# Five first transfers, Z's matrices first; a product in the wait at the loop; gates turned one expert earlier

## The chip, the cores and the metric

The kernel runs on the 8 cores of one Trainium2 chip. Every core works alone: no data goes from one to another. The time of a run is the device time of the slowest core, in microseconds (us). The kernel before took 226.69 us in the median of 3 runs (226.49 to 226.74).

## What is computed

Two rows of a batch, 1024 positions each of 256 features, go through two layers:

```python
# layer 0: a gated recurrence over the 1024 positions, then 14 experts, top 2
z = sigmoid(x_t @ W_z + h @ U_z + video @ C_z + b_z)
r = sigmoid(x_t @ W_r + h @ U_r + video @ C_r + b_r)
hh = tanh(x_t @ W + (r * h) @ U + video @ C + b)
h = (1 - z) * h + z * hh
probs = softmax(h @ gate_w.T);  w = top2(probs) / sum(top2(probs))
out_e = gelu(h @ w1[e] + b1[e]) @ w2[e] + b2[e]
x = x + clip(h + sum_e w_e * out_e, -100, 100)
# layer 1: weights of a mix scaled by cond and normed by row, then a feed-forward
# block with ternary weights and activations rounded to 8 bits, and x added
```

## The kernel before

Each core computes 256 of the 2048 positions of the output: every fourth one of its batch row. The recurrence is needed for all 1024 positions, though, and each core solves it as a whole, by passes over four blocks of 256 positions (`BL`, `NBL`). A pass takes the states of the pass before for `h` in the gates, so that the gates of a block are matrix products, and what is left is a linear scan along the block, one instruction of VectorE (L975, L1080). A "step" n is one block of one pass.

*The head.* The first transfers (SP, L249) bring x and the matrices of the input. ScalarE turns them into float16 (L665 `wx_hi`, L667 and L683 `x_hi`), TensorE multiplies them (L336). What the low half of the float16 loses is kept in `wx_lo` and `x_lo`, made by VectorE (`low_w` L921, `low_x` L903). The bias of a gate is video @ C + b: `condition` on VectorE (L930, L932) forms rows, TensorE sums them over the partitions with a product with ones (L418, `p_cond`), and `bias` on VectorE (L912 to L917) adds b and scales. Only then can ScalarE take the gates of step 0: L673 for z, L679 for the candidate, L688 for r's input.

*The rough passes.* Steps 4 to 15, in float16 with the high halves alone: products on TensorE, sigmoid and tanh on ScalarE (L697, L701, L705), q, `taken` and the scan on VectorE.

*The loop.* A loop whose body is passed once here. Its first four steps (16 to 19, `exact_r`, `exact_u`, `exact_z`) use high and low halves. A gate's sum is `project` (12 matmuls of x's projections) and two `products` of four matmuls on the states. The first states come from the rough scans by way of ScalarE (`first_states`, L764, semaphore `first_h`). Then eight steps carry only the change of the states (`delta_*`).

*The experts.* For expert e TensorE does `up(e, half)` (12 matmuls each) and `down(e)` (24 matmuls), two experts apart: down(0), up(2), down(1), up(3), down(2) and so on. ScalarE does the gelu (L818), the high half of the hidden values (L823) and of the weights (`high`, L808); VectorE the low halves (`hidden_low` L1220, `low` L1224) and the sum over the experts (`accumulate`, L1286), which needs the gates. VectorE computes the gates in a chain of small instructions that ends at L1253. TensorE turns them (`turn_gates`, L562), ScalarE copies them (L848), and TensorE multiplies them with the experts' output biases (`base`, L575) onto the states; VectorE copies that into `acc` (L1302) before anything is accumulated. `down(e)` uses one of two regions, so it waits for the accumulates of expert e - 2 (`acc_made`).

Each engine works strictly in the order in which the code is written; semaphores join them. The number of a wait is the count that the semaphore must have reached. SP issues all large transfers; they are worked off in the order of issue by the same 16 transfer engines.

## Time and profile before

| | us |
|---|---|
| median of the runs | 226.69 |
| the profiled execution | 226.72 |
| its span, slowest core (core 1) | 225.2 |
| spans of the other cores | 222.1 to 224.3 |
| head and rough passes, core 1 (to the loop's table load) | 55.3 |
| the loop, core 1 (55.32 to 121.66) | 66.3 |
| TensorE busy, core 1 | 187.3 (83%) |
| VectorE busy | 186.1 (83%) |
| ScalarE busy | 168.6 (75%) |

The span goes from the first instruction of a core to its last. A profile row of the timeline gives start, duration, engine, line, operation, what it writes and reads, the number of instructions merged, and in brackets the idle time of the engine ahead of it with what ended it. "PE" is TensorE, "DVE" VectorE, "ACT" ScalarE, "SP" the engine that issues the transfers. TensorE's clock has two levels, 1.2 and 2.4 GHz. The ends of matmuls are modelled, so starts are the safer numbers. The trace is of one execution.

### The profile page before, as it was taken

The page shows a single profiled execution, that of the slowest core. Times are in us where ns is not written, and L with a number is a line of the kernel's source. Part 1 is how long each engine was busy: PE and PEld are TensorE (multiplying, and loading weights), DVE is VectorE, ACT ScalarE, POOL GpSimd, SP SyncE. Part 2 cuts the span into 40 slices and gives each one's busy share as a digit, 9 for nine tenths or more (in the row PEclk, how much of TensorE's full clock was granted, in tenths as well). Part 3 has the DMA queues.
Part 4 walks back from the last instruction along what each step waited for, and adds up shares of the span by engine and source line. Part 5 has one row for each costly group of instructions (what it writes and reads, how often), then busy time and mean ns, then how long its engine had stood idle before and what let it go on. Part 6 is the DMA issues. An engine that isn't in the chain of part 4 may idle for free.

```text
span 225.2 us, 4594 instructions; the slowest of 8 cores (222.1 to 225.2 us)
## 1 busy us (share of the span) xinstructions
PE 187.3 (83%) x1409; PEld 141.8 (63%) x1409; DVE 186.1 (83%) x357; ACT 168.6 (75%) x312; POOL 9.0 (4%) x26
## 2 busy tenths in 40 slices
PE   0186789997899996777846999699999999998873
PEld 0064466665788873434425788588888888885332
DVE  0369979999968899999995575979999999867593
ACT  2348878887889888777673987959999979876651
POOL 7000000000000000000001204000000000000000
PEclk9999999999999999999985699999999999999999
DMA  4999980000088000000000799653510000000001
GB/s 117 283 304 351 342 298 22 0 4 0 3 234 325 4 1 0 0 3 0 0 0 0 236 284 370 237 186 109 210 63 0 0 3 0 4 0 1 0 3 47
DMA packets 4515, 22.77 MB, mean 101 GB/s; under 512 B 894, under 2 KB 1292, under 8 KB 2316
## 3 DMA queue, kind: packets, MB, share of 16 engines
q1 hardware_dynamic: 4348, 22.47, 30.2%
q8 instruction: 12, 0.20, 0.3%
q14 instruction: 11, 0.09, 0.1%
q10 hardware_dynamic: 144, 0.01, 0.0%
HBM read 22.21 MB, written 0.26 MB: 100 GB/s over the span
## 4 chain that ended last, share of the span: by engine, by line
PE 55%; DVE 18%; issue 13%; ACT 8%; DMA 3%; DVEq 1%; ACTq 0%
PE bank L336 17%; PE bank L523 16%; PE bank L537 10%; PE bank L542 5%; PE bank L331 3%; DVE room L1080 3%; DMA head<-in_first 3%; DVE room L1159 2%; DVE room L1092 2%; DVE room L1347 1%; DVE w_split_sb L1224 1%; DVE room L1286 1%; DVE main L1341 1%; ACT keep L673 1%; ACT room L679 1%
## 5 line engine op out<-in xcount | busy, mean ns | idle before, releaser
L336 PE MATMUL bank<-parts 128*128 128x256 f16 x192 | 28.9, 308 | 13.8 <-ACT parts L667 9.9
L717 ACT ACTIVATE room<-bank,vb_act 128x256 f32<-128x256 f32 x72 | 30.2, 477 | 10.9 <-PE bank L336 10.4
L523 PE MATMUL bank<-hT_hi,w_split_sb 128*128 128x256 f16 x224 | 35.6, 284 | 0.0
L336 PEld LDWEIGHTS bank<-parts 128*128 128x128 f16 x192 | 20.7, 111 | 18.8 <-issue 14.9
L818 ACT ACTIVATE room<-bank,b_sb 128x256 f32<-128x256 f32 x56 | 23.1, 466 | 7.6 <-PE bank L523 6.2
L537 PE MATMUL bank<-w_split_sb,room 128*128 128x256 f16 x208 | 24.8, 272 | 1.9 <-DVE room L1286 1.9
L331 PE MATMUL bank<-pre,ident_in 128*128 128x512 f16 x72 | 23.6, 382 | 2.2 <-DVE room L1092 2.2
L523 PEld LDWEIGHTS bank<-hT_hi,w_split_sb 128*128 128x128 f16 x224 | 22.8, 103 | 3.8 <-issue 0.5
L336 PE MATMUL bank<-room,parts 128*128 128x256 f16 x144 | 21.5, 272 | 3.3 <-DVE room L1165 3.3
L336 PE MATMUL bank<-state,parts 128*128 128x256 f16 x160 | 22.8, 273 | 0.8 <-ACT state L764 0.8
L537 PEld LDWEIGHTS bank<-w_split_sb,room 128*128 128x128 f16 x208 | 20.1, 98 | 4.7 <-issue 2.2
L523 PE MATMUL bank<-hT_lo,w_split_sb 128*128 128x256 f16 x112 | 22.4, 283 | 0.0
L336 PEld LDWEIGHTS bank<-room,parts 128*128 128x128 f16 x144 | 13.4, 97 | 13.0 <-issue 6.9
L1220 DVE TENSOR_TENSOR room<-room 128x1024 f16<-128x1024 f32 x13 | 15.8, 1219 | 6.3 <-ACT room L823 6.1
L1224 DVE SCALAR_TENSOR_TENSOR w_split_sb<-main,w_split_sb 128x1024 f16<-128x1024 f32 x16 | 19.1, 1216 | 0.4 <-ACT w_split_sb L808 0.2
L336 PEld LDWEIGHTS bank<-state,parts 128*128 128x128 f16 x160 | 15.6, 98 | 5.7 <-issue 1.3
L823 ACT ACTIVATE room<-room 128x512 f16<-128x512 f32 x26 | 16.4, 631 | 2.7 <-ACT room L818 0.4
L808 ACT ACTIVATE w_split_sb<-main 128x1024 f16<-128x1024 f32 x16 | 16.3, 1041 | 0.0
L975 DVE TENSOR_TENSOR_SCAN state<-keep,taken 128x515 f16<-128x515 f16 x12 | 14.7, 1226 | 0.0
L1080 DVE TENSOR_TENSOR_SCAN room<-room 128x515 f32<-128x515 f32 x12 | 14.7, 1222 | 0.0
L1286 DVE SCALAR_TENSOR_TENSOR room<-bank,room 128x256 f32<-128x256 f32 x28 | 12.2, 474 | 2.1 <-PE bank L542 1.9
L542 PE MATMUL bank<-w_split_sb,room 128*128 128x256 f16 x104 | 13.5, 273 | 0.0
(200 smaller groups left out, 320.6 us busy)
## 6 DMA issues: line engine op xcount, KB each, us to landing
main<-in_w SPq DMA_DIRECT2D x10, 1024.0 KB, 12.3
head<-in_w SPq DMA_DIRECT2D x4, 1024.0 KB, 8.2
head<-in_first SPq DMA_DIRECT2D x2, 768.0 KB, 9.8
head<-in_first SPq DMA_DIRECT2D x2, 512.0 KB, 9.6
pre<-in_wgT SPq DMA_DIRECT2D x1, 1024.0 KB, 13.4
pre<-in_wuT SPq DMA_DIRECT2D x1, 1024.0 KB, 14.0
pre<-in_wdT SPq DMA_DIRECT2D x1, 1024.0 KB, 17.2
head<-in_uw SPq DMA_DIRECT2D x1, 768.0 KB, 13.0
```

Of the source, the lines that this page charges most:

```text
L331: mm(sums(gt, n)[:], weights[:], pre[:, part, gt, n % NBL], start=(part == pieces[0]), stop=True, skip_group_check=True)
L336: last = mm(sum_m(gt, n, m), weights[:, gt, k, m * P:(m + 1) * P], values[:, k], start=(first and k + m == 0), stop=True, skip_group_check ...
L523: last = mm(p_up[e % 2][half][:, f % 2 * TOK:(f % 2 + 1) * TOK], w1_part(e, part)[:, k, f * P:(f + 1) * P], states[:, k], start=(i + k == ...
L537: mm(p_dn(e, t), hid_hi[:, e % 2, f, t * P:(t + 1) * P], w2_part(e, part)[:, f], start=(t + part + f == 0), stop=True, skip_group_check=True)
L542: last = mm(p_dn(e, t), hid_lo[:, e % 2, f, t * P:(t + 1) * P], w2_part(e, 0)[:, f], start=False, stop=True, skip_group_check=True)
L717: last = A(values[:, n % of, m], sum_m(gt, n, m), ACT.Tanh, bias=vb_act[:, gt * KD + m:gt * KD + m + 1], scale=0.5 / SUM_SCALE)
L808: A(w_part(e, which, 0), w_raw(e, which), ACT.Copy, scale=W_SCALE).then_inc(s["hi_made"], 1)
L818: A(hid[:, f], p_up[e % 2][half][:, f % 2 * TOK:(f % 2 + 1) * TOK], ACT.Gelu, bias=b1_sb[:, e, f:f + 1], scale=1.0 / PRE_SCALE).then_inc(s ...
L823: A(hid_hi[:, e % 2, 2 * half:2 * half + 2], hid[:, 2 * half:2 * half + 2], ACT.Copy).then_inc(s["hid32_made"], 1)
L1080: scan_ = V.tensor_tensor_scan(flat(state32[:, n % NBL])[:, 0:SPAN], flat(keep[:, n % 3])[:, 0:SPAN], flat(taken[:, n % 2])[:, 0:SPAN], 0. ...
L1220: V.tensor_tensor(hid_lo[:, e % 2], hid, hid_hi[:, e % 2], ALU.subtract).then_inc(s["hid_made"], 1)
L1224: V.scalar_tensor_tensor(out=w_part(e, which, 1), in0=w_raw(e, which), scalar=W_SCALE, in1=w_part(e, which, 0), op0=ALU.mult, op1=ALU.subt ...
```

## The change

It has three parts.

1. The head of x and the matrices is brought by five transfers of 512 KB in place of four (512, 768, 768, 512). The first holds Z's two matrices, the second x's first block and U's first matrix, the third U's second and R's first, the fourth R's second and x's second block, the fifth the last two blocks. VectorE begins with Z's conditioning; TensorE sums it ahead of its first product; the z gate of step 0 on ScalarE and what VectorE makes of it come ahead of R's weights and U's bias. U's low weights are made just ahead of the loop, and the wait for `zu_in` in the rough steps moves from R to Z.
2. At the loop's first step Z's `project` stands ahead of R's wait for the states. The wait for U's low weights moves into `exact_u`.
3. `turn_gates` is called behind `up(2, 0)` and `base` behind `up(2, 1)`; before, the calls were at expert 1. ScalarE's copy of the gates stands ahead of expert 2's gelu, and VectorE's copy of `base` and the accumulates of expert 0 ahead of `hidden_low(2)`.

```diff
@@ -68,7 +68,7 @@
-        CUTS = (0, 1024, 2560, 4096, 5120)
+        CUTS = (0, 1024, 2048, 3072, 4096, 5120)
         piece = lambda i: cut(head, i * 512, 512).rearrange("p (k e) -> p k e", k=KD)
         wx_raw = {Z_: piece(0), U_: piece(3), R_: piece(5)}
-        cw = {Z_: piece(2), U_: piece(4), R_: piece(6)}
-        x_raw = (piece(1), piece(7), piece(8), piece(9))
+        cw = {Z_: piece(1), U_: piece(4), R_: piece(6)}
+        x_raw = (piece(2), piece(7), piece(8), piece(9))
         uw = cut(head, 10 * 512, 3 * KD * D).rearrange("p (g k e) -> p g k e", g=3, k=KD)
@@ -216,4 +216,4 @@
-        ld_p = [ctx.enter_context(nc.semaphore(f"ld_p{i}")) for i in range(4)]
-        wx_in, cw_in, x_in = {Z_: 0, U_: 1, R_: 2}, {Z_: 1, U_: 1, R_: 2}, (0, 2, 3, 3)
+        ld_p = [ctx.enter_context(nc.semaphore(f"ld_p{i}")) for i in range(5)]
+        wx_in, cw_in, x_in = {Z_: 0, U_: 1, R_: 2}, {Z_: 0, U_: 2, R_: 3}, (1, 3, 4, 4)
         ld_e = [ctx.enter_context(nc.semaphore(f"ld_e{e}")) for e in range(NE)]
@@ -247,3 +247,3 @@
         def _(sp):
-            for i in range(4):
+            for i in range(5):
                 sp.dma_start(head[:, CUTS[i]:CUTS[i + 1]], a[f"first{i}"]).then_inc(ld_p[i], 16)
@@ -351,3 +351,2 @@
                 pe.wait_ge(s["r_in"], min(n - 1, NBL))
-                pe.wait_ge(s["zu_in"], min(n - 1, NBL))
                 inject(R_, n, ident_in)
@@ -357,2 +356,4 @@
             def rough_z(n):
+                pe.wait_ge(s["zu_in"], min(n - 1, NBL))
                 inject(Z_, n, ident_in)
@@ -375,2 +376,5 @@
                 project(R_, n)
+                if n == FIRST:
+                    project(Z_, n)
                 pe.wait_ge(s["first_h"], n - FIRST + 1)
@@ -381,4 +385,5 @@
             def exact_z(n):
-                bank_free(Z_, n)
-                project(Z_, n)
+                if n > FIRST:
+                    bank_free(Z_, n)
+                    project(Z_, n)
                 products(Z_, n, u_hi, before(n))
@@ -389,2 +394,3 @@
                 bank_free(U_, n)
+                pe.wait_ge(s["w_lo_made"], 3)
                 project(U_, n)
@@ -423,2 +429,4 @@
             for n in range(NBL):
+                if n == 0:
+                    condition(Z_)
                 pe.wait_ge(s["x_hi_made"], n + 1)
@@ -434,3 +442,3 @@
                     products(gt, n, wx_hi, x_hi[:, n], first=True).then_inc(s[name], 1)
-                    if n == 0:
+                    if n == 0 and gt != Z_:
                         condition(gt)
@@ -446,3 +454,4 @@
-            pe.wait_ge(s["w_lo_made"], 3)
+            pe.wait_ge(s["w_lo_made"], 2)
             def logits(t):
@@ -593,10 +602,10 @@
                     weight_sums()
-                if e == 1:
-                    turn_gates()
                 if e + 2 < NE:
                     up(e + 2, 0)
-                if e == 1:
-                    base()
+                if e == 0:
+                    turn_gates()
                 if e + 2 < NE:
                     up(e + 2, 1)
+                if e == 0:
+                    base()
@@ -661,2 +670,8 @@
+            def first_z(n):
+                act.wait_ge(s["z_pre"], n + 1)
+                for m in range(KD):
+                    last = A(keep16[:, n % 3, m, 1:BL + 1], sum_m(Z_, n, m), ACT.Sigmoid, bias=vb_keep[:, m:m + 1], scale=-1.0 / SUM_SCALE)
+                last.then_inc(s["zg_s"], 1)
@@ -666,10 +681,11 @@
                 if i == 0:
+                    act.wait_ge(ld_p[x_in[0]], 16)
                     A(x_hi[:, 0], x_raw[0], ACT.Copy, scale=X_SCALE).then_inc(s["x_hi_made"], 1)
-            for n in range(NBL):
-                if n == 0:
+                if i == 1:
                     act.wait_ge(s["vb_made"], 1)
-                act.wait_ge(s["z_pre"], n + 1)
-                for m in range(KD):
-                    last = A(keep16[:, n % 3, m, 1:BL + 1], sum_m(Z_, n, m), ACT.Sigmoid, bias=vb_keep[:, m:m + 1], scale=-1.0 / SUM_SCALE)
-                last.then_inc(s["zg_s"], 1)
+                    first_z(0)
+            for n in range(NBL):
+                if n:
+                    first_z(n)
                 if n == 0:
@@ -843,7 +859,6 @@
+            act.wait_ge(s["gateT_made"], 1)
+            A(gateT, p_small[0:NE, P:P + TOK], ACT.Copy).then_inc(s["gateT_copied"], 1)
             for e in range(2, NE):
                 hidden(e)
-                if e == 2:
-                    act.wait_ge(s["gateT_made"], 1)
-                    A(gateT, p_small[0:NE, P:P + TOK], ACT.Copy).then_inc(s["gateT_copied"], 1)
                 if e < NE - 1:
@@ -934,10 +949,2 @@
-            low_w(0, Z_)
-            low_x(0)
-            condition(0, Z_)
-            condition(1, U_)
-            bias(0, Z_)
-            bias(1, U_)
-            condition(2, R_)
-            dve.wait_ge(s["edges_made"], 9)
@@ -989,6 +996,18 @@
+            condition(0, Z_)
+            low_w(0, Z_)
+            bias(0, Z_)
+            low_x(0)
+            condition(1, U_)
+            dve.wait_ge(s["vb_made"], 1)
+            rough_zs(0)
+            enter(Z_, 0)
+            bias(1, U_)
+            condition(2, R_)
             dve.wait_ge(s["vb_made"], 2)
+            dve.wait_ge(s["edges_made"], 9)
             for n in range(NBL):
-                rough_zs(n)
-                enter(Z_, n)
+                if n:
+                    rough_zs(n)
+                    enter(Z_, n)
                 dve.wait_ge(s["cand_s"], n + 1)
@@ -1009,3 +1028,2 @@
                     masked_sum()
-                    low_w(1, U_)
                 if n == 1:
@@ -1046,2 +1064,3 @@
             low_x(3)
+            low_w(1, U_)
@@ -1293,2 +1312,6 @@
+            dve.wait_ge(s["base_made"], 1)
+            V.tensor_copy(acc.rearrange("p n d -> p (n d)"), p_base[:, 0:NT * D]).then_inc(s["base_taken"], 1)
+            dve.wait_ge(s["base_taken"], 1)
+            accumulate(0)
             for e in range(1, NE):
@@ -1299,7 +1322,2 @@
                     low(e + 3, 0)
-                if e == 1:
-                    dve.wait_ge(s["base_made"], 1)
-                    V.tensor_copy(acc.rearrange("p n d -> p (n d)"), p_base[:, 0:NT * D]).then_inc(s["base_taken"], 1)
-                    dve.wait_ge(s["base_taken"], 1)
-                    accumulate(0)
                 accumulate(e)
@@ -1423,6 +1441,7 @@
             **shared,
-            "first0": lay(np.concatenate((wz, xs[0]), 1)),
-            "first1": lay(np.concatenate((cz, wh, ch), 1)),
-            "first2": lay(np.concatenate((wr, cr, xs[1]), 1)),
-            "first3": lay(np.concatenate((xs[2], xs[3]), 1)),
+            "first0": lay(np.concatenate((wz, cz), 1)),
+            "first1": lay(np.concatenate((xs[0], wh), 1)),
+            "first2": lay(np.concatenate((ch, wr), 1)),
+            "first3": lay(np.concatenate((cr, xs[1]), 1)),
+            "first4": lay(np.concatenate((xs[2], xs[3]), 1)),
             "small": lay(np.concatenate((cond[b].reshape(KD, P).T, bias, real), 1)),
```

VectorE in the head, from its first work on data, before (`head` is what the first transfers bring, `parts` the float16 halves, `pre` the inputs of the gates, `ld_p` the transfers' semaphores):

```order
L921 SCALAR_TENSOR_TENSOR parts<-head,parts 128x512 [waits ld_c,wx_hi_made]
L903 SCALAR_TENSOR_TENSOR parts<-head,parts 128x512 [waits x_hi_made]
L930 TENSOR_SCALAR cond_rows<-head,small 128x256 [waits ld_p1]
L932 SCALAR_TENSOR_TENSOR cond_rows<-head,small,cond_rows 128x256 [waits cond_first]
L930 TENSOR_SCALAR cond_rows<-head,small 128x256 [waits ld_p1]
L932 SCALAR_TENSOR_TENSOR cond_rows<-head,small,cond_rows 128x256 [waits cond_first]
L912 TENSOR_TENSOR vb<-bank6,small 128x2 [waits cond_made]
L915 TENSOR_SCALAR vb_keep<-vb 128x2 [waits vb_chain]
L916 TENSOR_SCALAR vb_act<-vb 128x2
L917 TENSOR_SCALAR vb_in<-vb 128x2
L912 TENSOR_TENSOR vb<-bank7,small 128x2 [waits cond_made]
L916 TENSOR_SCALAR vb_act<-vb 128x2 [waits vb_chain]
```

VectorE at the same place now:

```order
L945 TENSOR_SCALAR cond_rows<-head,small 128x256 [waits ld_c,ld_p0]
L947 SCALAR_TENSOR_TENSOR cond_rows<-head,small,cond_rows 128x256 [waits cond_first]
L936 SCALAR_TENSOR_TENSOR parts<-head,parts 128x512 [waits wx_hi_made]
L927 TENSOR_TENSOR vb<-bank6,small 128x2 [waits cond_made]
L930 TENSOR_SCALAR vb_keep<-vb 128x2 [waits vb_chain]
L931 TENSOR_SCALAR vb_act<-vb 128x2
L932 TENSOR_SCALAR vb_in<-vb 128x2
L918 SCALAR_TENSOR_TENSOR parts<-head,parts 128x512 [waits x_hi_made]
L945 TENSOR_SCALAR cond_rows<-head,small 128x256 [waits ld_p2]
L947 SCALAR_TENSOR_TENSOR cond_rows<-head,small,cond_rows 128x256 [waits cond_first]
L989 TENSOR_SCALAR room<-keep16 128x2x256 [waits vb_made,zg_s]
L992 SCALAR_TENSOR_TENSOR pre<-bank2,vb_in 128x512
```

Z's conditioning is now ahead of its low weights and waits for the first transfer; U's, two rows in front of the first bias before, stands behind x's low half, and the scaling of z (L989) and Z's entry (L992) are ahead of U's bias.

TensorE from the loop's first instruction, before (bank0 is R's sum, bank2 Z's):

```order
L336 MATMUL bank0<-parts 128x256 [waits hT_low,hT_made]
L336 MATMUL bank0<-parts 128x256 x7
L336 MATMUL bank0<-parts 128x256 [waits x_lo_made]
L336 MATMUL bank0<-parts 128x256 x3
L336 MATMUL bank0<-state16,parts 128x256 [waits first_h]
L336 MATMUL bank0<-state16,parts 128x256 x3
L336 MATMUL bank0<-state16,parts 128x256 [waits u_lo_made]
L336 MATMUL bank0<-state16,parts 128x256 x3
L336 MATMUL bank2<-parts 128x256 x8
L336 MATMUL bank2<-parts 128x256 [waits x_lo_made]
L336 MATMUL bank2<-parts 128x256 x3
```

TensorE at the same place now:

```order
L336 MATMUL bank0<-parts 128x256 [waits hT_low,hT_made]
L336 MATMUL bank0<-parts 128x256 x7
L336 MATMUL bank0<-parts 128x256 [waits x_lo_made]
L336 MATMUL bank0<-parts 128x256 x3
L336 MATMUL bank2<-parts 128x256 x8
L336 MATMUL bank2<-parts 128x256 [waits x_lo_made]
L336 MATMUL bank2<-parts 128x256 x3
L336 MATMUL bank0<-state16,parts 128x256 [waits first_h]
L336 MATMUL bank0<-state16,parts 128x256 x3
L336 MATMUL bank0<-state16,parts 128x256 [waits u_lo_made]
L336 MATMUL bank0<-state16,parts 128x256 x3
```

Z's twelve matmuls on `parts` stand between R's twelve and R's wait for `first_h`.

TensorE in the experts, before, from the second half of down(1) to `base` (bank5 is down(1), bank2 and bank3 up(3)):

```order
L542 MATMUL bank5<-w_split_sb,room 128x256 [waits hid_made]
L542 MATMUL bank5<-w_split_sb,room 128x256 x7
L562 MATMUL bank6<-ident,room 14x128 [waits gate_made]
L562 MATMUL bank6<-ident,room 14x128
L523 MATMUL bank2<-hT_hi,w_split_sb 128x256 [waits lo_made,hid32_made]
L523 MATMUL bank2<-hT_hi,w_split_sb 128x256 x3
L523 MATMUL bank2<-hT_lo,w_split_sb 128x256 x2
L523 MATMUL bank2<-hT_hi,w_split_sb 128x256 x4
L523 MATMUL bank2<-hT_lo,w_split_sb 128x256 x2
L575 MATMUL bank7<-b2_sb,room 128x256 [waits gateT_copied]
L575 MATMUL bank7<-b2_sb,room 128x256
L523 MATMUL bank3<-hT_hi,w_split_sb 128x256 [waits hid32_made]
```

TensorE now, from the end of up(2, 0) (bank0) to down(1):

```order
L532 MATMUL bank0<-hT_hi,w_split_sb 128x256 x4
L532 MATMUL bank0<-hT_lo,w_split_sb 128x256 x2
L571 MATMUL bank6<-ident,room 14x128 [waits gate_made]
L571 MATMUL bank6<-ident,room 14x128
L532 MATMUL bank1<-hT_hi,w_split_sb 128x256 [waits hid32_made]
L532 MATMUL bank1<-hT_hi,w_split_sb 128x256 x3
L532 MATMUL bank1<-hT_lo,w_split_sb 128x256 x2
L532 MATMUL bank1<-hT_hi,w_split_sb 128x256 x4
L532 MATMUL bank1<-hT_lo,w_split_sb 128x256 x2
L584 MATMUL bank7<-b2_sb,room 128x256 [waits gateT_copied]
L584 MATMUL bank7<-b2_sb,room 128x256
L546 MATMUL bank5<-w_split_sb,room 128x256 [waits hid32_made]
```

The transposes and `base` enclose up(2, 1) (bank1), ahead of down(1), where they enclosed up(3, 0) behind it.

## Rows read from the trace of the kernel before

**Rows 1.** Spans of the cores: us, mean granted clock; core 1.

```profile
core 1: 225.2 us, clock 0.977
```

**Rows 2.** Timeline of core 1, head: start us, us, engine, line, what [idle before].

```profile
8.51 0.63 ACT L665 ACTIVATE parts<-head 128x512 f16<-128x512 f32 x1 [5.45 <-DMA head<-in_first]
...
10.37 0.63 ACT L665 ACTIVATE parts<-head 128x512 f16<-128x512 f32 x1 [0.70 <-DMA head<-in_first]
10.47 0.35 DVE L930 TENSOR_SCALAR cond_rows<-head,small 128x256 f32<-128x256 f32 x1
...
11.56 0.98 PE L418 MATMUL bank<-ones,cond_rows 128*128 128x1 f32 x4 [0.63 <-DVE cond_rows L932]
...
12.95 0.63 ACT L665 ACTIVATE parts<-head 128x512 f16<-128x512 f32 x1 [1.95 <-DMA head<-in_first]
...
13.21 0.85 PE L418 MATMUL bank<-ones,cond_rows 128*128 128x1 f32 x4
...
14.17 0.16 DVE L912 TENSOR_TENSOR vb<-bank,small 128x2 f32<-128x2 f32 x1 [0.95 <-PE bank L418]
...
14.58 0.35 DVE L930 TENSOR_SCALAR cond_rows<-head,small 128x256 f32<-128x256 f32 x1
...
16.90 0.16 DVE L912 TENSOR_TENSOR vb<-bank,small 128x2 f32<-128x2 f32 x1
...
17.94 0.84 ACT L688 ACTIVATE pre<-bank,vb_in 128x256 f16<-128x256 f32 x2 [1.76 <-DVE vb_in L917]
...
25.23 2.72 PE L336 MATMUL bank<-parts 128*128 128x256 f16 x12 [1.39 <-ACT parts L683]
```

**Rows 3.** Chain of work that ended last, core 1: start us, us, what.

```profile
57.48 22.90 PE bank L336 x208
```

**Rows 4.** Timeline of core 1, first experts.

```profile
133.40 0.60 PE L523 MATMUL bank<-hT_hi,w_split_sb 128*128 128x256 f16 x4
...
133.88 0.19 DVE L1253 TENSOR_TENSOR room<-room 128x28 f32<-128x28 f32 x1
...
135.91 0.84 ACT L818 ACTIVATE room<-bank,b_sb 128x256 f32<-128x256 f32 x2 [0.84 <-DVE room L1220]
...
138.63 0.38 PE L562 MATMUL bank<-ident,room 128*14 128x128 f32 x2
...
139.10 1.23 DVE L1220 TENSOR_TENSOR room<-room 128x1024 f16<-128x1024 f32 x1 [2.20 <-ACT room L823]
...
140.25 1.13 PE L575 MATMUL bank<-b_sb,room 14*128 14x256 f32 x4
...
144.70 1.91 PE L537 MATMUL bank<-w_split_sb,room 128*128 128x256 f16 x16 [1.91 <-DVE room L1286]
```

**Rows 5.** Timeline of core 6, head.

```profile
10.32 0.63 ACT L665 ACTIVATE parts<-head 128x512 f16<-128x512 f32 x1 [2.03 <-DMA head<-in_first]
...
12.63 0.63 ACT L665 ACTIVATE parts<-head 128x512 f16<-128x512 f32 x1 [1.68 <-DMA head<-in_first]
...
17.81 0.84 ACT L688 ACTIVATE pre<-bank,vb_in 128x256 f16<-128x256 f32 x2 [1.75 <-DVE vb_in L917]
```

**Rows 6.** Transfers by line, core 1: size, us from issue to landing.

```profile
small<-in_small ACTq DMA_DIRECT2D x1, 5.5 KB, 7.6
```

**Rows 7.** Core 1, 9 to 14 us: busy us by engine, clock, DMA share, GB/s.

```profile
9.00:14.00 5.00, 3.45 (x17) 2.72 (x18) 3.26 (x10) 2.34 (x6) 0.00 (x0) 1.00 0.98 325
```

**Rows 8.** Timeline of core 1, start of the loop.

```profile
55.22 1.47 PE L336 MATMUL bank<-parts 128*128 128x256 f16 x12 [0.62 <-PEq L466]
...
57.48 1.03 PE L336 MATMUL bank<-state,parts 128*128 128x256 f16 x8 [0.79 <-ACT state L764]
...
60.64 0.69 DVE L1141 SCALAR_TENSOR_TENSOR rh_kept<-room,state 128x512 f16<-128x512 f32 x1
...
64.03 1.04 PE L336 MATMUL bank<-rh_kept,parts 128*128 128x256 f16 x8
...
67.35 0.84 ACT L717 ACTIVATE room<-bank,vb_act 128x256 f32<-128x256 f32 x2 [0.81 <-PE bank L336]
```

8 lines of the change are left out of this document (4 added, 4 removed).

## The prediction, made before the changed kernel had run

> **What bounds the kernel now.** I read the spans of the cores first, then the chain of work that ended last, then the timeline of the slowest core in three places: the head (8 to 26 us), the start of the loop (55 to 68 us) and the first experts (133 to 150 us). Core 1 is the slowest [rows 1]; its profiled execution took 226.72 us, 1.5 us more than its span of 225.2, and the median of the runs shown is 226.69, so a sum against 226.72 needs no correction.
>
> The reader is to see three different limits. In the head the path is a chain of hand-overs: ScalarE's first r input (L688) starts at 17.94 after 1.76 us of idle, released by the third bias on VectorE [rows 2]. From there ScalarE has work without a break for some 7 us, so what moves that start moves what follows. From 57.48 TensorE alone is the chain for 22.90 us and 208 matmuls [rows 3]. In the experts TensorE works through 24 matmuls after 24 except in one place, 1.91 us of idle at 144.70 [rows 4].
>
> **The first transfers.** The four transfers land at 8.51, 10.37 and 12.95 by ScalarE's waits for them on core 1 [rows 2], the last later. Now there are five of 512 KB: Z's two matrices, then x's first block with U's first, then U's second with R's first, then the rest. Linear between the old landings (the second old piece is 768 KB, and 512 of it are the second new one): new second at 8.51 + 2/3 x 1.86 = 9.75, third at 10.37 + 1/3 x 2.58 = 11.23, fourth where the old third landed, 12.95.
>
> The chain from there, in steps read from [rows 2]: a conditioning on VectorE (L930) to its matmul on TensorE (L418) takes 11.56 - 10.47 = 1.09; the matmul to the bias L912 takes 0.96 (13.21 to 14.17), or about 1.1 when all four matmuls are cold and counted (0.98 plus the hand-over); the bias to the next conditioning 0.41 (14.17 to 14.58); again 1.09 to L418; then 1.1 to the third bias, and 1.04 from it to L688 (16.90 to 17.94). In the kernel before two conditionings stood in front of the first bias, which waited for the second transfer; its whole chain is 17.94 - 10.37 = 7.57 on core 1, and 17.81 - 10.32 = 7.49 on core 6 [rows 2, 5], so it hangs on the second landing. Now it hangs on the third: 1.09 + 0.96 + 0.41 + 1.09 + 1.1 + 1.04 = 5.7 behind it. On core 6: 10.32 + 1/3 x 2.31 = 11.09, plus 5.7 = 16.8, against 17.81: 1.0 us gained. Core 1 is different, since its first piece lands late. Z's conditioning now starts the whole VectorE queue, and it also needs the small tensor, issued at 1.06 and 7.6 us on its way [rows 6]: 8.7. Then L418 at 9.8, the bias at 10.85, x's low part at 11.35, U's conditioning at 11.95 rather than 11.25, and 5.7 more gives 17.65: 0.3 gained. TensorE's Z product (x's block lands at 9.75, converted by 10.4) stands behind Z's conditioning matmuls until 10.75 and ends at 11.8, so ScalarE's first gate at 11.9 is earlier than the 13.5 of before and binds nothing. VectorE's z scaling and Z's entry are moved ahead of U's bias (12.7 to 13.5), into its wait for TensorE. I take 0.4 us for the slowest core, near its own 0.3; the ends are 1.0 (core 6's pattern) and -0.6 (below).
>
> The piece that speaks against this is the fifth transfer. In core 1's row for 9 to 14 us the transfer engines are busy 0.98 of the time at 325 GB/s [rows 7]: the pieces queue on full engines, and one more issue of about 0.63 us on SP stands ahead of no transfer that anything waits for early. By the Trainium skill, "DMA: Bandwidth & Descriptors", section "Bandwidth", transfers should be batched to 1 MiB or more to get 75% of the peak, with 64 KB at 32% and 1 MB at 78%; an estimate by its table makes 512 KB pieces some 7% slower than 768 KB ones, some 0.7 us later at the fourth landing. The page's rule is about a transfer by itself, and here the trace shows the engines full with several in flight. From rows the bound is this: the third new piece cannot well land later than the third old one, which holds twice its bytes behind the second (12.95): 12.95 + 5.7 = 18.6, so -0.6.
>
> U's low weights (L921, 0.69) leave VectorE's queue in the first block. I cost that at nothing: in the head VectorE waits for ScalarE, not the other way round. R's rough product no longer waits for `zu_in`: nothing too, for what follows waits for the scan on VectorE.
>
> **The start of the loop.** TensorE projects R (12 matmuls) from 55.22, and takes up R's state products at 57.48 [rows 8]. A matmul of the chain behind it takes 22.90 / 208 = 0.110 us [rows 3], and 0.109 where several stand in a row (1.47 for twelve, of which 0.27 is the last one's modelled length: 1.20 / 11). So the twelve take 1.31 and leave 57.48 - 55.22 - 1.31 = 0.95 unused. Z's projection, 12 matmuls, is 1.31 and now stands there: R's products start at 57.84, 0.36 later than before, and Z's end 0.95 earlier. All TensorE's work behind it comes 0.95 earlier if the others follow. They nearly don't: ScalarE's gates of R start 0.36 later, its next operations are back to back, and Z's gate is only 0.1 earlier. But ScalarE idles 0.81 before Z's second gate (67.35) [rows 8], which takes that up, and what VectorE waits for there comes from ScalarE. VectorE also gets U's low weights (0.6 net) just before `rh_kept` at 60.64: it becomes 61.25, ready at 61.95, and TensorE needs it at 64.03 - 0.95 = 63.08 [rows 8]. U's projection waits for those weights themselves: ready at about 61.4, asked for at 62.72 - 0.95 = 61.77. Cover 0.35 us. What is queued behind that wait is TensorE's whole stream. Value 0.95; ends 0 and 0.95.
>
> **The gates.** Before, the transposes (L562) stood behind down(1), and `base` (L575, 1.06 us to the next) inside up(3). VectorE's copy of `base` and the two accumulates of expert 0 therefore came behind two 1.2 us weight splits, and down(2) waited for them until 144.70 [rows 4]. The gates were made at 133.88 + 0.19 = 134.07, though [rows 4]. Now TensorE does up(2, first half) 133.40 to 134.71, transposes (0.22) with the gates 0.6 us old, second half to 136.24, `base` to 137.30, down(1) (24 x 0.109 = 2.62) to 139.92, up(3) to 142.54. The same work in another order, so it arrives at down(2) at about 142.6 and not at 144.70: 2.1 us, if nothing it waits for is later. ScalarE copies the gates at 135.2 to 135.6, in an idle stretch of 0.84 that ends at 135.91 [rows 4], so `base` at 136.24 doesn't wait. VectorE's weight split ends at about 136.9, and it stands idle for 2.20 until 139.10 [rows 4]. Now the copy of `base` comes at 137.4, accumulates at 138.3 and 138.7, hidden_low(2) at 139.15 against 139.10. The moved work (0.87 + 0.82 = 1.7) fills the idle stretch. Its next split waits for ScalarE, which is 0.56 earlier as the gates' copy is gone from there; it runs 140.3 to 141.5, and down(2) may start: 1.1 us of cover. Behind it an expert is 48 matmuls, 5.24 us; VectorE's next inputs come from TensorE and ScalarE and are 2.1 earlier with them, so its waits stay as long as they are. Value 2.1; ends 1.0 and 2.2.
>
> **The sum.** 0.4 + 0.95 + 2.1 = 3.45: 226.72 - 3.45 = 223.3 us.
>
> **Rivals.** What a measurement of this kernel can tell from no change is about 0.2%, 0.45 us.
> 1. *The loop is bound by ScalarE and VectorE, and Z's product was hidden.* For: ScalarE is only 0.1 ahead for one block. Against: TensorE is the whole chain for 22.90 us [rows 3]. Then 226.72 - 2.5 = 224.2.
> 2. *VectorE takes over at down(2).* For: copy and accumulates now stand ahead of hidden_low(2), and a late gates' copy holds `base`, which holds down(1) and all behind. Against: 1.1 us of cover. With half of the term gone, 224.4; with ScalarE's copy falling behind the hidden values of expert 2 too, 225.
> 3. *The pieces land late or in another order,* so that head gives -0.6 instead of 0.4: 224.3. The table of the Trainium skill cited above points here.
> 4. *Slower: TensorE falls to its lower level in the rough blocks.* Its pace at 25.23 is 12 matmuls in 2.72 [rows 2], the pace of 1.2 GHz, against 1.47 in the loop [rows 8]: (2.72 - 1.47) / 12 = 0.104 more for each. A rough block is twelve of these and three injections of twice the columns, 18 units, and at 0.213 a unit 3.8 us of TensorE where a block now lasts 2.2 (twelve of them from about 28 to 55.22): +1.6 each. The head has fewer back-to-back matmuls than before, so the rise could come later; from the third cold block on the change loses (two make 3.2). With three cold, 223.3 + 4.8 = 228.1. Against: TensorE's work in blocks 1 to 3 is unchanged.
> 5. *It does not do what it says:* the loop's wait moves to U's low weights and the gates' to VectorE: 226.6.
>
> **Chances.** Forecast (223.3, its own range 222.2 to 223.9) 0.63; rival 1 0.09; rival 2 0.10; rival 3 0.12; rival 4 0.03; rival 5 0.03. Faster by over 0.2% 0.94, within 0.2% 0.03, slower 0.03. The range goes from head 1.0, with another 0.5 if the slowest core's third block is not cold (226.72 - 4.55 = 222.1) up to 224.5, which takes in rivals 1 and 3 and the better part of 2.
>
> **What the profile after would show.** L688's successor at 17.65 or earlier on the slowest core, and a copy of x's block waiting for a landing near 9.75; 24 matmuls together from 55.22 less the head's gain with no idle before R's state products, and the loop 0.95 shorter; the transposes inside up(2), no idle before down(2), and the sum from the gates to the end 2.1 shorter. Wrong would be: TensorE idle on VectorE's splits at down(2) or at U's first projection, or a third piece at 12 us or later.

## The result and the profile after

The changed kernel took 223.3 us in the median of 4 runs (223.09 to 223.63), the kernel before 226.59 beside it (226.21 to 226.74). The ratio is 0.9848, 95% interval 0.9831 to 0.9864. In some executions of any kernel here the cores of one die show a lower granted clock and take some per cent longer; they are left out of the medians and ratios below. The forecast was 223.3, and its steps were read against one execution of 223.22 us, whose slowest core is core 1 again.

Spans by core, the changed kernel (against 225.2 in [rows 1]):

```profile
core 1: 221.7 us, clock 0.985
```

Core 1 is 3.5 us shorter. I cut its span at four marks that both kernels have: ScalarE's table load ahead of the loop (L770, now L786), the one behind it (L826, now L842), and TensorE's two mix products (L607, now L616).

| stage, core 1 | before | after | difference | forecast |
|---|---|---|---|---|
| start to the loop | 55.32 | 54.63 | -0.69 | -0.4 |
| the loop | 66.34 | 65.40 | -0.94 | -0.95 |
| experts, to the first mix product | 82.87 | 80.64 | -2.23 | -2.1 |
| first to second mix product | 1.35 | 1.70 | +0.35 | 0 |

What follows the second mix product takes 19.3 in both. The sum is right to a tenth, though two of its terms were not: the head gave 0.3 more than forecast, and the last stage lost 0.35 that no step had. That the two cancel is luck.

Timeline of the head, core 1 of the changed kernel (start, duration, engine, line, operation, tiles, count, idle time ahead and what ended it), which answers to [rows 2]:

```profile
7.14 0.35 DVE L945 TENSOR_SCALAR cond_rows<-head,small 128x256 f32<-128x256 f32 x1 [5.71 <-DMA small<-in_small]
...
9.85 0.63 ACT L683 ACTIVATE parts<-head 128x512 f16<-128x512 f32 x1 [2.36 <-DMA head<-in_first]
...
10.58 0.69 DVE L918 SCALAR_TENSOR_TENSOR parts<-head,parts 128x512 f16<-128x512 f32 x1 [0.68 <-ACT parts L683]
...
11.19 0.35 DVE L945 TENSOR_SCALAR cond_rows<-head,small 128x256 f32<-128x256 f32 x1
...
16.18 0.16 DVE L927 TENSOR_TENSOR vb<-bank,small 128x2 f32<-128x2 f32 x1 [0.22 <-PE bank L424]
16.86 0.17 DVE L931 TENSOR_SCALAR vb_act<-vb 128x2 f32<-128x2 f32 x1 [0.52 <-DVE vb L927]
16.94 0.16 DVE L932 TENSOR_SCALAR vb_in<-vb 128x2 f32<-128x2 f32 x1
```

The r input (L704, before L688) starts at 17.25 and not at 17.94. x's block comes at 9.85 (forecast 9.75). U's conditioning (L945 at 11.19) has no wait of its own: it stands behind x's low part, which ScalarE's copy of that block released, so on this core the chain hangs on the second piece, but only just: the third lands at 11.04. On core 6 it hangs on the third, as forecast:

```profile
11.21 0.35 DVE L945 TENSOR_SCALAR cond_rows<-head,small 128x256 f32<-128x256 f32 x1 [0.35 <-DMA head<-in_first]
...
13.81 0.35 DVE L945 TENSOR_SCALAR cond_rows<-head,small 128x256 f32<-128x256 f32 x1
...
17.06 0.84 ACT L704 ACTIVATE pre<-bank,vb_in 128x256 f16<-128x256 f32 x2 [1.65 <-DVE vb_in L932]
```

That is 5.85 from U's conditioning to the r input, and 5.84 to 5.86 on cores 0, 2, 4 and 5 too. The forecast was 5.7, and 16.8 on this core. On cores 3 and 7 the chain hangs on the fourth piece, with R's second matrix, which no step of the forecast had bind. Core 3:

```profile
12.67 0.35 DVE L945 TENSOR_SCALAR cond_rows<-head,small 128x256 f32<-128x256 f32 x1 [0.77 <-DMA head<-in_first]
```

There the r input comes 6.71 behind U's conditioning, on core 7 6.07.

The loop's start, core 1 (before: [rows 8]), and the first experts (before: [rows 4]):

```profile
54.53 2.78 PE L336 MATMUL bank<-parts 128*128 128x256 f16 x24 [0.61 <-PEq L475]
...
57.15 1.91 PE L336 MATMUL bank<-state,parts 128*128 128x256 f16 x16
...
60.55 0.68 DVE L1160 SCALAR_TENSOR_TENSOR rh_kept<-room,state 128x512 f16<-128x512 f32 x1
...
62.39 0.82 PE L336 MATMUL bank<-rh_kept,parts 128*128 128x256 f16 x6
...
132.85 0.38 PE L571 MATMUL bank<-ident,room 128*14 128x128 f32 x2
...
134.47 1.13 PE L584 MATMUL bank<-b_sb,room 14*128 14x256 f32 x4
...
135.71 0.69 DVE L1314 COPY room<-bank 128x512 f32<-128x512 f32 x1 [0.66 <-PE bank L584]
136.58 0.88 DVE L1305 SCALAR_TENSOR_TENSOR room<-bank,room 128x256 f32<-128x256 f32 x2 [0.18 <-DVE room L1314]
...
137.37 1.22 DVE L1239 TENSOR_TENSOR room<-room 128x1024 f16<-128x1024 f32 x1
...
138.50 2.36 DVE L1243 SCALAR_TENSOR_TENSOR w_split_sb<-main,w_split_sb 128x1024 f16<-128x1024 f32 x2
...
140.78 1.91 PE L546 MATMUL bank<-w_split_sb,room 128*128 128x256 f16 x16
```

24 projections run together and the state products follow with no idle time; the 1.91 us of idle ahead of down(2) in [rows 4] is gone.

What no step of the forecast had is in the last stage. Its rows on core 1, first the kernel before, then the changed one:

```profile
204.53 1.10 PE L607 MATMUL bank<-room 128*128 128x256 f32 x4 [0.39 <-DVE room L1292]
204.91 0.29 DVE L1290 TENSOR_SCALAR room<-room 128x256 f32<-128x256 f32 x1
205.31 0.43 DVE L1292 TENSOR_TENSOR room<-x_res,room 128x256 f32<-128x256 f32 x1
...
205.88 1.10 PE L607 MATMUL bank<-room 128*128 128x256 f32 x4 [0.24 <-DVE room L1292]
```

```profile
200.67 1.10 PE L616 MATMUL bank<-room 128*128 128x256 f32 x4 [0.39 <-DVE room L1311]
201.05 0.29 DVE L1309 TENSOR_SCALAR room<-room 128x256 f32<-128x256 f32 x1
201.80 0.43 DVE L1311 TENSOR_TENSOR room<-x_res,room 128x256 f32<-128x256 f32 x1 [0.46 <-DVE room L1309]
...
202.37 1.10 PE L616 MATMUL bank<-room 128*128 128x256 f32 x4 [0.60 <-DVE room L1311]
203.15 0.86 DVE L1337 TENSOR_REDUCE room<-bank 128x1 f32<-128x256 f32 x2 [0.92 <-PE bank L616]
```

The same instruction starts 0.40 us behind its predecessor before (204.91 to 205.31) and 0.75 after (201.05 to 201.80), on all eight cores, and no line near it was changed. The 0.52 us in front of L931 in the head looks alike: two small instructions of one engine, nothing to wait for between them. The kernel before has its like in the same chain, one instruction later:

```profile
17.17 0.17 DVE L916 TENSOR_SCALAR vb_act<-vb 128x2 f32<-128x2 f32 x1
17.62 0.17 DVE L917 TENSOR_SCALAR vb_in<-vb 128x2 f32<-128x2 f32 x1 [0.28 <-issue]
```

### The profile page after: what moved, and what is told of

It reads as the page before. It is cut to its first block, busy times and chain, and to the rows that moved or that the text cites. A ratio compares the mean times of both kernels' runs of the same rounds, so it can differ in the third digit from the quotient of the medians.

```text
span 221.7 us, 4601 instructions; the slowest of 8 cores (218.5 to 221.7 us)
## 1 busy us (share of the span) xinstructions
PE 185.9 (84%) x1409; PEld 141.5 (64%) x1409; DVE 186.1 (84%) x357; ACT 168.5 (76%) x312; POOL 9.0 (4%) x26
## 4 chain that ended last, share of the span: by engine, by line
PE 52%; DVE 17%; issue 15%; ACT 9%; DMA 4%; DVEq 1%; PEldq 0%; SPq 0%; ACTq 0%; PEld 0%
PE bank L336 17%; PE bank L532 14%; PE bank L546 10%; PE bank L551 5%; DMA head<-in_first 4%; DVE room L1099 3%; PE bank L331 3%; DVE room L1178 2%; DVE room L1111 2%; ACT room L834 1%; ACT keep L674 1%; DVE room L1365 1%; ACT room L695 1%; DVE main L1359 1%; ACT pre L704 1%
## 5 line engine op out<-in xcount | busy, mean ns | idle before, releaser
L532 PE MATMUL bank<-hT_hi,w_split_sb 128*128 128x256 f16 x224 | 34.6, 278 | 1.0 <-ACT room L839 1.0
L532 PE MATMUL bank<-hT_lo,w_split_sb 128*128 128x256 f16 x112 | 21.9, 278 | 0.0
## 6 DMA issues: line engine op xcount, KB each, us to landing
pre<-in_wgT SPq DMA_DIRECT2D x1, 1024.0 KB, 13.3
pre<-in_wdT SPq DMA_DIRECT2D x1, 1024.0 KB, 16.8
```

The costliest lines, as they stand in the source:

```text
L532: last = mm(p_up[e % 2][half][:, f % 2 * TOK:(f % 2 + 1) * TOK], w1_part(e, part)[:, k, f * P:(f + 1) * P], states[:, k], start=(i + k == ...
```

## The experiments

### The parts alone

Three kernels have one part each: *gates_only*, *loop_only* (with U's low weights just ahead of the loop), and *head_only* (U's low weights left in VectorE's first block). A fourth tests an idea on the stall.

> The kernel before with the third part alone (the gates' transposes inside up(2), base behind it, the copy of base and expert 0's accumulates first on VectorE). Theory A (the parts add up, each where its own wait ends): 2.2 us faster than before, 224.4 to 224.5, ratio 0.990; the loop (ScalarE's table load L770 to TensorE's mix product) unchanged in its first step and shorter only at down(2), and the tail between the two mix products stays at 1.35 us, as before. Rival B (VectorE's new order takes over somewhere behind down(2), and the rest of the change hides that): less than 1.5 us, 225.2 or more. Rival C (the 0.35 us that the tail lost in the changed kernel comes from this part, by the moved instructions of VectorE): 1.85 us, with 1.70 between the two mix products.

Measured: 224.33, ratio 0.9915 (0.9892 to 0.9937). Experts 80.83 in the median of the cores against 82.80 before and 80.66 in the changed kernel; mix products 1.35 apart. Theory A holds and C falls: the gates do not cause the loss at the end.

> The kernel before with the second part alone (Z's projection ahead of R's wait for the states, U's low weights just ahead of the loop, their wait in U's step). Theory A: 0.94 us faster, 225.65, ratio 0.9959, with 24 matmuls of projections from the loop's start and no idle before the state products; the tail at 1.35 us between the mix products. Rival (Z's projection was hidden work and the 0.94 us of the changed kernel is owed to the shifted start): within 0.4 us of before, 226.2 or more.

Measured: 226.0, ratio 0.9985 (0.9969 to 1.0). The loop is 65.39 on core 1, as A said, and the mix products are 1.35 apart, but the time gained 0.5 only, by the ratio 0.3. Some of the rest went in the rough passes: from the first r input to the loop's table load it is 37.19 where it was 36.84, and 37.72 where it was 37.38 (the cores whose third rough block is slower, see rival 4 below). A row of VectorE in them, core 1:

```profile
43.57 0.29 DVE L988 TENSOR_SCALAR room<-keep 128x512 f16<-128x512 f16 x1 [0.28 <-issue]
```

The kernel before has no such idle time on this line. So the two theories were both short: the gain in the loop is real, and a stall ahead of it took 0.35 back.

> The kernel before with the first part alone (five transfers, Z's matrices first, the new order in the head), U's low weights left in VectorE's first block. Theory A: the head is 0.7 us shorter, but VectorE's program has one more waiting instruction ahead, which moves a fixed stall of about 0.4 us onto the second x1 addition (L1292's successor), so that the two mix products are 1.70 us apart instead of 1.35: net 0.35 us, 226.25, ratio 0.9985. Rival (the tail's 0.35 us belongs to the gates or to the loop part): 0.7 us, 225.9, with 1.35 between the mix products.

Measured: 226.25, ratio 0.9987 (0.9968 to 1.0005), and 1.70 between the mix products on all cores. Theory A: the loss at the end belongs to the head part, which touches nothing there.

By their ratios the three parts alone gain 1.9, 0.3 and 0.3 us, and 3.4 together. Of the difference, 0.35 is a stall that *loop_only* has and the whole change has not (below); what is left is within the intervals.

> The changed kernel with VectorE's eight edge memsets of the first microseconds done by four (same elements), and nothing else changed. Theory A (VectorE stalls where a fixed position of its instruction stream is passed, whatever stands there): with four instructions fewer ahead, the stall of 0.52 at L931 leaves the chain to r's first input, which starts 0.35 to 0.4 us earlier behind the third bias, and the stall of 0.46 at L1311 falls on the reduction that waits for TensorE anyway, so the mix products are 1.35 apart: 0.75 us faster than the changed kernel, about 222.5, ratio to before 0.982. Rival (the stalls belong to those instructions, a dependence on small operands or on x's arrival): nothing changes, 223.3, both stalls stay at 0.52 and 0.46.

```diff
-                for column in (0, BL + 1):
-                    V.memset(of[:, :, :, column:column + 1], 0.0).then_inc(s["edges_made"], 1)
+                V.memset(of[:, :, :, 0:BL + 2:BL + 1], 0.0).then_inc(s["edges_made"], 1)
```

Measured: 223.6, ratio 0.9876 (0.9857 to 0.9896). Both stalls left their places as A said: from U's conditioning to the r input 5.44 on core 1 (9.16 to 14.60) and not 5.85, and 1.35 between the mix products. Yet the run was no faster, and by the ratio 0.6 slower. Rows of VectorE on core 1:

```profile
42.32 1.23 DVE L981 TENSOR_TENSOR_SCAN state<-keep,taken 128x515 f16<-128x515 f16 x1 [0.23 <-issue]
...
201.42 0.42 DVE L1336 TENSOR_REDUCE room<-bank 128x1 f32<-128x256 f32 x1 [0.36 <-issue]
```

The stalls are in other places now: the rough passes lost 0.32, the loop 0.35 (65.75), the experts 0.35 (81.01), and what follows the second mix product 0.35 (19.63 against 19.28 on core 0). These 1.37 less the 0.41 and 0.35 gained are the 0.6. The rival, that they belong to their instructions, is out, and theory A's time with it: it had counted two stalls where there are more.

### Where the stalls are

I then counted VectorE's instructions in the traces, waits included, from the first that a core records; the 59th is here the one that has 59 ahead of it. The shortest gap over the eight cores between the start of an instruction and the one ahead of it, in ns, at six places:

```
kernel      59th          187th         315th          443rd         571st          699th
before      443 L917      334 copy      0              462 L1200     394            1282 wait
changed     472 L931      26            1136           465 L1218     945            417 L1311
loop_only   443 L923      416 L988      0              462           394            1281 wait
short4      435 L978      416 scan      417 L1127      429 L236      445            416 L1336
```

Where the same instructions stand at another count, their gap is 0.3 to 0.4 us shorter, unless something longer covers it. The places are 128 apart. A place costs nothing where VectorE works on a long instruction or waits for another engine (0, 26, 334, 394, 945, 1136 and 1282 above are such), and 0.35 where the engine is the bound. In the changed kernel three places cost something: the 59th, the 443rd and the 699th. The head part put one wait more ahead, which moved the 699th place from a wait for TensorE, 0.92 us long, onto the second x1 addition.

In the changed kernel's list of transfers there is a queue that brings instructions:

```profile
q8 instruction: 12, 0.20, 0.3%
q14 instruction: 11, 0.09, 0.1%
```

0.09 MB over 11 packets is about 8 KB each. By the Trainium skill, "Vector Engine (DVE) Microarchitecture Reference", section "Instruction fetch and dispatch (NX sequencer)", an instruction is exactly 64 bytes wide, and 128 of them are 8192 bytes. So the distance is that of these packets. The traces show more: where a place from the 187th on falls on an instruction of the engine itself with nothing to cover it, a packet of 8192 bytes of q14 starts 0.64 to 0.96 us behind the start of that instruction, on all cores (L1311 of the changed kernel, *head_only* and *head_cu*, L988 of *loop_only*, three places of *short4*). For L1311 at 201.80 on core 1, the row of q14 for 202 to 203 us:

```profile
q14 instruction: 1, 0.01, 3.3%
```

In *tail_shift*, below, where the place is moved away from that addition, no packet of q14 comes later than 7.5 us ahead of it. So the places go with the fetching of instructions in blocks. The packet comes behind the stall, so the stall is not the wait for that packet, and behind the 59th place none comes within 3 us. What takes the 0.35 us stays open.

Two kernels test the count. *tail_shift* adds 21 waits to the changed kernel that are met long before; *tuned* moves the 59th, 443rd, 571st and 699th place. `passed(k)` is k such waits, on a count long reached.

> The changed kernel with 21 waits more on VectorE, all for a count long reached, spread over experts 6 to 11: it does more and nothing useful. Theory A (a stall of about 0.4 us before the 59th instruction of VectorE and every 128th behind it, whatever it is): the stall before the 699th now falls ahead of the wait for expert 13's down product, the mix products are 1.35 apart instead of 1.70, all before experts 6 stays as it is, and the run is 0.35 us faster than the changed kernel, 222.9, ratio to before 0.983 to 0.984. Rival (the stall belongs to the x1 addition, for example x_res in the way or the number of semaphores): still 1.70, and 21 waits of 0.07 us cost something or nothing, 223.3 or more.

```diff
+                if 6 <= e <= 11:
+                    passed(3 + e // 9)
```

```profile
201.29 0.29 DVE L1313 TENSOR_SCALAR room<-room 128x256 f32<-128x256 f32 x1
201.69 0.42 DVE L1315 TENSOR_TENSOR room<-x_res,room 128x256 f32<-128x256 f32 x1
...
202.26 1.10 PE L616 MATMUL bank<-room 128*128 128x256 f32 x4 [0.24 <-DVE room L1315]
```

Measured: 223.12, ratio 0.9836 (0.981 to 0.9863). The addition is back to 0.40 behind its predecessor, 1.35 between the mix products on all cores, experts 80.70. With 21 instructions more the stage is 0.35 us shorter. Of all the gaps between neighbouring instructions of VectorE that this kernel shares with the changed one, the one ahead of the addition is the only one that changed by 0.3 to 0.5 us on at least seven cores. The whole time doesn't tell it from the changed kernel's ratio of 0.9848 (its interval is wider than the effect); the stage does.

> The changed kernel with waits for counts long reached as padding on VectorE, at four places, and four memsets for eight at the start, so that the stalls before its 59th, 187th, 315th, 443rd, 571st and 699th instruction all fall behind a long instruction or a longer wait: 4 instructions fewer at the start, 4 more behind a scan of the rough passes, 9 more behind scans late in the loop, 12 more in experts 6 to 11. Theory A (fixed positions): the head's chain 0.4 us shorter (as in short4) without what short4 lost in the rough passes (0.32), the loop (0.35), the experts and the tail; the end of the loop 0.37 shorter (the stall in its bookkeeping goes behind the last scan), the tail 0.35: about 1.1 us faster than the changed kernel, 222.2, ratio to before 0.9805. Rival (the padding itself costs, since VectorE works off each wait in about 0.07 us on a path that counts): 29 waits, up to 0.9 us given back in the loop, 223.0 or more.

```diff
+                if n == 6:
+                    passed(4)
...
                     scan(n - 1)
+                    if DELTA < n <= DELTA + 3:
+                        passed(3)
...
+                if 6 <= e <= 11:
+                    passed(2)
```

Measured: 222.94, ratio 0.9819 (0.9793 to 0.9844). The waits added are 25, not the 29 of the expectation. By stages theory A holds: the r input is 5.43 to 5.45 behind U's conditioning on all cores, the rough passes keep their two lengths (36.85 and 37.38), the loop is 65.40, the experts 80.28 to 80.34 on four cores (80.61 to 80.75 on seven in the changed kernel), the mix products 1.35 apart. The 1.1 us are there by stages; by the run it is some 0.7, and the intervals of the two kernels overlap, so that the run alone doesn't show it. In the profiled execution the first piece landed late (7.87 by ScalarE's wait on core 7). Three cores had 80.9 in the experts. There TensorE is at its lower level for longer. Core 2, one of the three, then core 0, both about 4 us behind the end of the loop:

```profile
120.94 1.06 PE L532 MATMUL bank<-hT_hi,w_split_sb 128*128 128x256 f16 x4
...
121.28 0.60 PE L532 MATMUL bank<-hT_hi,w_split_sb 128*128 128x256 f16 x4
```

From 4 to 5 us behind the end of the loop the granted clock is 0.50 on core 2 and 1.00 on core 0. Core 6 of the changed kernel, with 80.94, has 0.50 there too.

### The loop's product without U's weights

> The kernel before with Z's projection moved ahead of R's wait at the loop's first step, and nothing else: U's low weights stay in VectorE's first block. It separates two causes of the 0.5 us that loop_only gained in time where its loop stage gained 0.95. Theory A (loop_only's rough passes, from the first r input to the loop's table load, grew from 36.84 to 37.19 and more because one waiting pair fewer stands ahead and VectorE's stall at its 187th instruction then falls on L988): here VectorE's program is that of before, the rough passes stay at 36.84 (37.38 on cores with the slower third block), the loop is 65.40, and the run is 0.95 us faster, 225.55, ratio 0.9958. Rival (the head of the slowest core is later for another reason, the landings): rough passes as before but a time near 226.0 again.

Measured: 225.61, ratio 0.9952 (0.9936 to 0.9967); the loop 65.40, the rough passes 36.84 (37.37 on the one core with the slower third block). Theory A. So U's low weights, costed at nothing in the prediction, cost 0.35 in *loop_only* by what they shift and not by their work; in the changed kernel the head's extra wait brings the count back to where it was. By the ratios *loop_only* is 0.7 behind, twice that; six of its eight cores have the slower third block and one of this kernel's, but that is one execution each, so the other half stays open.

### VectorE's cover ahead of down(2)

> The changed kernel with three reductions without use put on VectorE behind expert 0's accumulates and ahead of hidden_low(2), 0.6 us each by the size (512 elements), 1.8 us in all. It measures the cover that VectorE has ahead of down(2), on which the gates' term rests: in the changed kernel the weight split that down(2) needs ends 1.1 us before TensorE takes it up. Theory A (cover 1.1 us): down(2) starts 0.7 us later, with that idle time on TensorE ahead of it, and the stage from the end of the loop to the mix product grows from 80.65 to 81.35; 224.0. Rival B (VectorE is already the bound there): 1.8 us more, 225.1. Rival C (later waits take it up again, the bound is TensorE's work behind): idle time at down(2), but the stage stays at 80.65 to 80.9.

```diff
             accumulate(0)
+            for c in (5, 6, 7):
+                V.tensor_reduce(warm[:, c:c + 1], hT_all[:], XY, ALU.max, apply_absolute_value=True)
```

Core 1 of this kernel:

```profile
138.37 2.35 DVE L1243 SCALAR_TENSOR_TENSOR w_split_sb<-main,w_split_sb 128x1024 f16<-128x1024 f32 x2
...
139.95 1.91 PE L546 MATMUL bank<-w_split_sb,room 128*128 128x256 f16 x16 [0.92 <-DVE w_split_sb L1243]
```

Measured: 223.86, ratio 0.9893 (0.9865 to 0.992); experts 81.70, 1.05 more than in the changed kernel. The reductions took 1.86 us in all. Counted from the end of the loop, the splits start 1.89 later (20.36 against 18.47) and down(2) 1.19 later (21.94 against 20.75). So the cover is 0.7 and not the 1.1 that I read as start of TensorE less end of the split: TensorE takes up the product 0.4 after the split it waits for ends (138.37 + 1.18 = 139.55 to 139.95), and that hand-over belongs to the path. The three more instructions also move the 699th place off the addition, and the mix products are 1.35 apart. By stages that makes the kernel 0.7 slower than the changed one; it is 0.6 by the medians and 1.0 by the ratios.

### A shorter head

> The changed kernel with U's second matrix (C) in the second piece beside x's first block and U's first (W) in the third, U's conditioning summed by TensorE ahead of U's product, and VectorE's Z scaling and Z entry behind U's bias. It tests the step of the prediction that the head's chain hangs on the landing of the piece with U's second matrix. Theory A: in the changed kernel the first r input starts 5.95 us behind the third landing on most cores; here U's conditioning starts at the second landing, some 1.6 us earlier, R's at about 3.35 us before the r input, bound by the fourth landing (12.3 on core 1 of the changed kernel) or U's bias (12.9): the r input at 15.6 to 16.3 instead of 17.25, 1.0 to 1.6 us faster, 221.7 to 222.3, ratio 0.979 to 0.981. Rival (the chain then hangs on U's product, which waits for W_u from the third piece by way of ScalarE, and what VectorE must do behind the candidate gate): 0.3 us or less, 223.0.

```diff
-            "first1": lay(np.concatenate((xs[0], wh), 1)),
-            "first2": lay(np.concatenate((ch, wr), 1)),
+            "first1": lay(np.concatenate((xs[0], ch), 1)),
+            "first2": lay(np.concatenate((wh, wr), 1)),
...
             bias(0, Z_)
+            condition(1, U_)
             low_x(0)
-            condition(1, U_)
+            bias(1, U_)
             dve.wait_ge(s["vb_made"], 1)
             rough_zs(0)
+            condition(2, R_)
             enter(Z_, 0)
-            bias(1, U_)
-            condition(2, R_)
```

Measured: 222.91, ratio 0.9833 (0.9806 to 0.986): 0.4 us, the rival's size and within the intervals. U's conditioning starts at 10.02 on core 1, 1.2 us before that of the changed kernel, but R's only at 13.20, 0.8 before it: from the one to the other it is now 3.18 and not 2.80. What stands between them on core 1:

```profile
11.52 0.63 ACT L682 ACTIVATE parts<-head 128x512 f16<-128x512 f32 x1 [1.89 <-DMA head<-in_first]
...
12.99 0.30 DVE L991 TENSOR_SCALAR room<-keep 128x512 f16<-128x512 f16 x1 [0.28 <-ACT keep L676]
13.20 0.35 DVE L947 TENSOR_SCALAR cond_rows<-head,small 128x256 f32<-128x256 f32 x1
```

R's conditioning stands behind VectorE's scaling of z, that waits for ScalarE's z gate, and the gate stands in ScalarE's order behind U's first matrix, which waits for the third piece. So the chain still hangs on the third landing by another way, and on the fourth on two cores only (0 and 4). R's conditioning to the r input is 3.24 here and 3.25 on core 6 of the changed kernel, the stall in both.

> head_cu and tuned together: U's second matrix in the second piece with its conditioning first, and VectorE's stalls moved behind long instructions and waits. Theory A (they add up): the first r input at the fourth landing plus 2.95 us (3.35 in head_cu less the stall of 0.4), or 4.6 behind the third; loop end 0.35 and tail 0.35 shorter as in tuned; 222.1 to 222.4, ratio to before 0.980. Rival (TensorE's slow matmuls of the head are the bound once the stall is gone, or the third rough block more often runs at TensorE's lower level, 0.53 us, and takes back what the head gains): 222.9, as either of the two alone.

Core 1:

```profile
9.64 0.35 DVE L950 TENSOR_SCALAR cond_rows<-head,small 128x256 f32<-128x256 f32 x1
...
11.07 0.85 PE L424 MATMUL bank<-ones,cond_rows 128*128 128x1 f32 x4
...
12.71 0.35 DVE L950 TENSOR_SCALAR cond_rows<-head,small 128x256 f32<-128x256 f32 x1
...
15.54 0.84 ACT L706 ACTIVATE pre<-bank,vb_in 128x256 f16<-128x256 f32 x2 [1.29 <-DVE vb_in L937]
```

Measured: 221.31, ratio 0.9781 (0.9759 to 0.9802), 2.0 us below the changed kernel and with an interval that lies clear of its own. From R's conditioning to the r input it is 2.83, 0.41 less than in *head_cu*; experts 80.29, mix products 1.35 apart. By the ratios it is 1.5 rather than 2.0. Of this, 0.7 are the two later places and 0.4 the one in the head; the rest, 0.4 to 0.9, is the new order and the landings of these runs, which I can't take apart wholly (the slowest r input is at 15.91, against 17.25). The new order has a part in it: counted from Z's conditioning, the r input comes at 8.36 to 8.56 on all cores, and in the changed kernel at 9.12 to 10.11. This version beats both kernels.

> As best1, but R's second matrix comes in the third piece and R's first in the fourth. Theory A (in head_cu the r input hangs on the fourth landing by R's conditioning, 3.35 us behind it on six of eight cores): it now hangs there by R's product only, some 2.3 us behind, and the run gains 0.5 us on best1, 221.7. Rival (TensorE's chain of slow matmuls in the head, twelve products and eight conditioning sums of 0.24 us each from 10.7 on, ends no earlier): the r input within 0.2 us of best1's, and so is the time.

Measured: 221.78, ratio 0.9785 (0.9759 to 0.981). The r inputs of its slow cores stand at 15.44 to 16.57: no gain, as the rival said. Its reason isn't shown, and another is. In *best1* R's conditioning waits for no landing on any core: it comes 2.87 behind U's on six of the eight, by what VectorE does in between. With R's second matrix earlier it is 2.87 or 2.88 on six again. R's first matrix is later now: on core 4 ScalarE waits 0.94 us for it, until 13.37, and the r input is 3.33 behind R's conditioning and not 2.83.

## Why the prediction was right, and where it was not

**The head: right in mechanism, two sizes off.** The chain hangs on the landing of the piece with U's second matrix, on five cores 5.85 behind U's conditioning; forecast 5.7, on core 6 a gain of 0.75 and not 1.0. The term that was short is the 0.96 from the matmul to the bias; on core 6 it is 1.09 (12.31 to 13.40). The last term, 1.04, came out only because the stall is in that stretch before and after (L917, then L931). On core 1 it was the other way: the step that took 7.6 us for the small tensor [rows 6] put Z's conditioning at 8.7, and it came at 7.14. What remained there was x's low part in front of U's conditioning, a step that the prediction had seen (11.95 rather than 11.25) with the wrong reason. Core 1 gained 0.69 and not 0.3. That is an arrival time of one execution, taken as a constant: over the kernels here the first landing lies between 4.5 and 8.5 us, and about half of the cores come late. Nor did the forecast see the fourth piece bind, as it does on cores 3 and 7.

**Pieces of 512 KB: right.** x's block at 9.85 against 9.75 from a straight line, the third piece at 11.2 on core 6 against 11.09. One core's landing varies by more than that from execution to execution, so the mean over the eight cores says more: the first four pieces hold as many bytes as the first three did, and have landed at 11.9 against 11.8, all five at 13.3 against 13.3. The rule of the Trainium skill cited in the prediction ("DMA: Bandwidth & Descriptors", "Bandwidth") would have made them later, 0.7 at the fourth landing by the prediction's estimate; these traces show 0.1. Rival 3 is out.

**The loop: right.** 0.94 against 0.95, with the 24 matmuls and no idle time; `rh_kept` stands 0.70 earlier with the start of the loop 0.69 earlier and U's weights ahead of it (60.55 + 0.69 = 61.24, forecast 61.25). U's weights are done at 60.63 and U's projection starts at 61.08, so the cover of 0.35 was 0.45. Rival 1 is out.

**The gates: right.** 2.23 against 2.1 on core 1, 1.75 to 2.24 over the cores. `base` comes at 134.47, which is 136.1 on the clock of before (forecast 136.24), and down(2) at 142.4 (forecast 142.6). The term for VectorE's cover, 1.1, was mis-sized by the hand-over; it is 0.7, still enough, so rival 2 did not come about.

**U's low weights at nothing: wrong by its reason.** The step looked for who waits for the 0.69 us of work. The work is hidden; the place in the instruction stream is not (*loop_only* against *proj_only*, 0.35).

**"Its waits stay as long as they are": wrong.** This step carried the forecast from down(2) to the end, and the end lost 0.35. The experiments put it on one wait more in the head, over 600 instructions earlier. The idle time of 0.28 put down to "issue" in front of L917, shown above, went into the hand-over of 1.04 [rows 2] instead of being asked about.

**Rival 4, the lower level of TensorE: did not decide, its mechanism is there.** In the changed kernel, cores 1 and 2, third block:

```profile
24.54 2.72 PE L336 MATMUL bank<-parts 128*128 128x256 f16 x12 [1.40 <-ACT parts L699]
...
23.33 1.87 PE L336 MATMUL bank<-parts 128*128 128x256 f16 x12 [2.65 <-ACT parts L699]
```

The first has the pace of 1.2 GHz throughout. The granted clock doesn't say so: from 24 to 26 us it is 1.00 on core 1 and 0.57 on core 2, so the level is read here from the pace. From the r input to the loop it is then 37.38, and 36.85 otherwise: 0.53 us for this block, not the 1.6 that the rival put on a rough block. With the head of before, one core of eight has it in the kernel before and in *proj_only*, four in *gates_only*, six in *loop_only*; with that of the change three in the changed kernel and in *head_only*, two in *short4*, four in *tail_shift*, five in *cover*. That is 12 of 32 against 17 of 40: it varies with the execution, and no effect of the change shows.
